# First adjacency tile issued ahead of the weights, bias sums in the third layer's bank, refitted filling lists

**Profiler page.** How to read it: one execution, slowest core, us unless ns; L and a number is a source line. 1 busy time by engine, 2 the same in 40 slices (tenths; PEclk the granted TensorE clock), 3 DMA queues, 4 the chain that set the end, 5 groups by cost and what they waited for, 6 DMA issues and landing times.

```text
span 466.0 us, 7902 instructions
## 1 busy us (share of the span) xinstructions
PE 430.5 (92%) x2414; PEld 356.9 (77%) x2414; DVE 373.4 (80%) x1049; ACT 327.9 (70%) x755; POOL 307.7 (66%) x267
## 2 busy tenths in 40 slices
PE   3388878899999999999999999999999999999996
PEld 3234657688888878888888788888887888888886
DVE  2357978798899898989799797979889797766753
ACT  1428967597777878698777868787777866666541
POOL 0427975988787886868777787878687875613221
PEclk9689989899999999999999999999999999999999
DMA  8999949958484857759584867869485305051351
GB/s 199 221 221 220 196 99 218 205 198 175 149 193 99 236 114 229 138 190 200 169 184 93 230 116 224 165 187 201 119 221 116 128 4 185 5 162 42 126 191 46
DMA packets 79637, 74.74 MB, mean 160 GB/s; under 512 B 10936, under 2 KB 73164, under 8 KB 79596
## 3 DMA queue, kind: packets, MB, share of 16 engines
q1 hardware_dynamic: 76866, 72.93, 64.7%
q10 hardware_dynamic: 2730, 1.32, 1.3%
HBM read 69.25 MB, written 4.98 MB: 159 GB/s over the span
## 4 chain that ended last, share of the span: by engine, by line
PE 54%; DVE 23%; DMA 9%; issue 6%; SPq 5%; ACT 1%; POOL 1%; ACTq 0%; POOLq 0%
PE bank L991 11%; PE bank L993 10%; PE bank L992 10%; PE bank L1092 10%; PE bank L1034 5%; DMA raw<-adj 5%; DVE h2e L616 4%; PE bank L1004 3%; DMA gate_all<-gate_rows 3%; DVE weight L663 3%; DVE gate_hi L669 3%; DVE adjT L552 2%; PE bank L1057 2%; DVE bn L594 2%; DVE x L587 2%
## 5 line engine op out<-in xcount | busy, mean ns | idle before, releaser
L440 POOL TENSOR_TENSOR adj_lo<-adjT,adj_hi 128x512 fp32r<-128x512 f32 x112 | 149.3, 1336 | 28.1 <-ACT adj_hi L786 28.0
L447 POOL TENSOR_TENSOR h1e_lo<-h1e,h1e_hi 128x512 fp32r<-128x512 f32 x48 | 62.3, 1298 | 67.5 <-ACT h1e L894 67.5
L1092 PE MATMUL bank<-e_sb,h2e 128*128 128x128 f32 x768 | 96.6, 276 | 4.4 <-DVE h2e L616 4.4
L1092 PEld LDWEIGHTS bank<-e_sb,h2e 128*128 128x128 f32 x768 | 93.0, 192 | 9.7 <-DVE h2e L616 6.5
L552 DVE STREAM_TRANSPOSE adjT<-raw 128x512 f32<-128x512 f32 x128 | 86.3, 689 | 13.6 <-POOL raw L416 8.7
L616 DVE SCALAR_TENSOR_TENSOR h2e<-bank,neg_eb,gate_all 128x512 f32<-128x512 f32 x96 | 69.3, 722 | 30.0 <-DMA gate_all<-gate_rows 22.2
L893 ACT ACTIVATE h1e_hi<-bank,bias_cols 128x512 fp32r<-128x512 f32 x96 | 65.5, 683 | 38.1 <-PE bank L993 37.9
L786 ACT ACTIVATE adj_hi<-adjT 128x512 fp32r<-128x512 f32 x112 | 68.2, 625 | 4.3 <-DVE adjT L552 4.3
L894 ACT ACTIVATE h1e<-bank,bias_cols 128x512 f32<-128x512 f32 x96 | 65.2, 679 | 0.0
L606 DVE TENSOR_TENSOR h1e_lo<-h1e,h1e_hi 128x512 fp32r<-128x512 f32 x48 | 44.8, 934 | 7.8 <-ACT h1e L894 7.3
L991 PE MATMUL bank<-adj_hi,xn_lo 128*128 128x512 f32 x112 | 46.9, 419 | 3.9 <-POOL adj_lo L440 3.9
(11 more groups left out here) (117 smaller groups left out, 812.5 us busy)
## 6 DMA issues: line engine op xcount, KB each, us to landing
raw<-adj SPq DMA_DIRECT2D x60, 512.0 KB, 9.6
gate_all<-gate_rows SPq DMA_DIRECT2D x48, 512.0 KB, 5.5
x<-x SPq DMA_DIRECT2D x16, 256.0 KB, 3.0
y_out<-y SPq DMA_DIRECT2D x16, 256.0 KB, 2.5
x_perm<-x SPq DMA_DIRECT2D x60, 64.0 KB, 2.1
raw<-adj ACTq DMA_DIRECT2D x4, 256.0 KB, 7.4
raw<-adj SPq DMA_DIRECT2D x4, 256.0 KB, 8.5
gate_rows<-gatesT SPq DMA_DIRECT2D x64, 12.0 KB
```

What stands on the lines that cost most here:

```text
L440: nc.gpsimd.tensor_tensor(adj_lo[:, n % SLOTS, :], adjT[:, n % RING, :], adj_hi[:, n % SLOTS, :].bitcast(F32), ALU.subtract).then_inc(s_ad ...
L447: nc.gpsimd.tensor_tensor(h1e_lo[:, e % 2, :], h1e[:, e % 2, :], h1e_hi[:, e % 2, :].bitcast(F32), ALU.subtract).then_inc(s_h1lo["pool"], 1)
L1092: last = mm(acc[:, n], h2e[:, e % 2, n], e3_sb[:, e, :], start=(e == 0 and k == 0), stop=False, skip_group_check=True)
```

**Old kernel.**

| what | value |
| --- | --- |
| time, median of 3 (lowest, highest) | 466.91 us (465.47, 467.14) |
| the profiled execution: its time, its span | 467.87 us, 466.0 us |
| busy: PE, DVE, ACT, POOL | 430.5, 373.4, 327.9, 307.7 us |
| PE busy in 0 to 20, 20 to 36, 36 to 58, 58 to 80 us | 6.26, 13.35, 18.11, 18.10 us |
| granted TensorE clock in the same stretches | 0.89, 0.82, 1.00, 0.92 |
| PE busy in 180 to 400 us, granted clock | 216.02 of 220 us, 1.00 |
| transfers in the first 60 us | 12.34 MB, mean 206 GB/s |

**Task.**

```python
def _L0_gnn_ref(x, adj, eps, W1, b1, W2, b2):
    aggregated = jnp.einsum('bnm,bmd->bnd', adj, x)
    h = (1.0 + eps) * x + aggregated
    h = jax.nn.relu(h @ W1 + b1)
    return h @ W2 + b2

def _L0_ffn_ref(features, ...):            # E = 6 experts, TOP_K = 2
    rh = relu(features @ router_w1 + router_b1)
    expert_logits = softmax(rh @ router_w2 + router_b2)
    top_w, top_i = jax.lax.top_k(expert_logits, TOP_K)
    routing_weights = softmax(top_w)
    h1 = relu(einsum('bsd,edh->bseh', features, expert_w1) + expert_b1)
    h2 = relu(einsum('bseh,ehf->bsef', h1, expert_w2) + expert_b2)
    expert_out = einsum('bsef,efo->bseo', h2, expert_w3) + expert_b3
    ...                                    # sum of the two chosen, weighted

x = x + _L0_gnn_ref(_layernorm(x), adj, ...)
x = x + _L0_ffn_ref(_layernorm(x), ...)
```

**Patch.** SyncE issues its half of the first adjacency tile (with the x it needs) right after eps and the first x, then W1, the small weights and rw1, then the x of the residual, the second adjacency tile, and the first two expert weights last. The bias sums and their turned form go to unused columns of `acc`, the third layer's bank; the wait for `c_stack` moves from the first `expert2` to the first `expert3`, and the three steps of this chain come later in the lists. The burst of identity matmuls at the start waits for eps in place of x, and has 18 matmuls instead of 16. The filling lists of GpSimd, VectorE, ScalarE and TensorE are put in another order: among others both parts of the first diagonal come ahead of the weight splits, and all weight splits ahead of the third tile's work. The loops and everything behind them stay.

```diff
--- before.py
+++ after.py
@@ -351,16 +351,15 @@
                 sp.dma_start(e3_sb[:, :, :], ew3.rearrange("e d h -> d e h")).then_inc(s_e3, 16)
 
             sp.dma_start(eps_col[:, :], eps.rearrange("(a n) -> a n", a=1).broadcast_to([P, 1])).then_inc(s_eps, 16)
+            load_x_perm(0)
+            reload_adj(0)
+            load_W1()
+            load_weights()
+            load_rw1()
             load_x(0)
-            load_x_perm(0)
+            reload_adj(1)
             load_e1()
-            load_W1()
-            load_x_perm(1)
-            load_weights()
             load_e2()
-            load_rw1()
-            reload_adj(0)
-            reload_adj(1)
             load_x_perm(2)
             load_x_perm(3)
             reload_adj(2)
@@ -466,20 +465,20 @@
             rsqrt1(0)
             add_diagonal(0, 0)
             rsqrt1(1)
+            add_diagonal(0, 1)
             weight_low(0)
-            add_diagonal(0, 1)
+            weight_low(1)
             add_b2(0)
             add_diagonal(1, 0)
             add_diagonal(1, 1)
-            weight_low(1)
+            rsqrt2(0)
+            weight_low(2)
+            weight_low(3)
             rsqrt1(2)
-            weight_low(2)
-            rsqrt2(0)
             xn_low(2)
             rsqrt1(3)
             add_diagonal(2, 1)
             add_diagonal(2, 0)
-            weight_low(3)
             adj_low(2, 0)
             add_b2(1)
             add_b2(2)
@@ -681,7 +680,7 @@
             def split_bias_terms():
                 dve.wait_ge(s_setup_pe, 2)
                 steps = Steps(dve, s_c, 0)
-                steps.then(TT(cT[:, :], z2[0][:, 0:E], eb3_col, ALU.add))
+                steps.then(TT(cT[:, :], acc[:, P:P + E], eb3_col, ALU.add))
                 steps.then(v_.tensor_copy(cT_hi[:, :], cT[:, :]))
                 TT(cT_stack[:, 2 * E:3 * E], cT[:, :], cT_hi[:, :].bitcast(F32), ALU.subtract)
                 v_.tensor_copy(cT_stack[:, 0:E], cT_hi[:, :].bitcast(F32))
@@ -689,7 +688,7 @@
 
             def copy_bias_terms():
                 dve.wait_ge(s_setup_pe, 3)
-                v_.tensor_copy(c_stack[:, :], z2[1][:, 0:P]).then_inc(s_c, 1)
+                v_.tensor_copy(c_stack[:, :], acc[:, 2 * P:3 * P]).then_inc(s_c, 1)
 
             dve.wait_ge(s_setup, SETUP)
             dve.wait_ge(s_ident, 3)
@@ -700,9 +699,9 @@
                              None, ALU.mult).then_inc(s_eye, 1)
 
             ln1_stats(0)
-            ln1_stats(1)
             transpose_adj(0, 0)
             transpose_adj(0, 1)
+            ln1_stats(1)
             transpose_adj(0, 2)
             transpose_adj(0, 3)
             transpose_adj(0, 4)
@@ -710,17 +709,17 @@
             transpose_adj(0, 6)
             transpose_adj(0, 7)
             h_lo(0)
-            ln1_stats(2)
             transpose_adj(1, 0)
-            ln1_stats(3)
             residual(0)
             ln2_stats(0)
             transpose_adj(1, 1)
             transpose_adj(1, 2)
             transpose_adj(1, 3)
             transpose_adj(1, 4)
+            ln1_stats(2)
             transpose_adj(1, 5)
             transpose_adj(1, 6)
+            ln1_stats(3)
             transpose_adj(1, 7)
             x_lo(0)
             transpose_adj(2, 0)
@@ -731,18 +730,18 @@
             transpose_adj(2, 4)
             h_lo(1)
             less_max(0)
-            split_bias_terms()
             top_two(0)
             transpose_adj(2, 5)
             gate_parts(0)
             turn_gates(0)
-            copy_bias_terms()
             transpose_adj(2, 6)
             h1_low(0, 1)
+            split_bias_terms()
             residual(1)
             ln2_stats(1)
             transpose_adj(2, 7)
             h1_low(0, 3)
+            copy_bias_terms()
 
             for i in range(0, NT + 1):
                 transpose_adj(i + 3, 0)
@@ -905,34 +904,34 @@
             load_x_quarters(act, 1, (0, 1))
             load_first_adj(act, (0, 1), 1)
             load_biases(act)
-            weight_high(0)
             moments1(0)
             offset1(0)
             norm1(0)
-            weight_high(1)
             moments1(1)
             offset1(1)
             norm1(1)
-            weight_high(2)
+            weight_high(0)
             h_hi(0)
+            weight_high(1)
             h1(0, 0)
             h1(0, 1)
+            moments2(0)
+            offset2(0)
+            norm2(0)
+            weight_high(2)
+            x_hi(0)
+            weight_high(3)
             moments1(2)
-            weight_high(3)
             offset1(2)
             norm1(2)
-            moments2(0)
             xn_high(2)
             moments1(3)
-            offset2(0)
-            norm2(0)
             offset1(3)
-            x_hi(0)
+            router_hidden(0)
             norm1(3)
-            adj_high(2, 0)
-            router_hidden(0)
             h_hi(1)
             xn_high(3)
+            adj_high(2, 0)
             adj_high(2, 1)
             expert_h1(0, 0)
             adj_high(2, 2)
@@ -1073,7 +1072,6 @@
             def expert2(t, e):
                 if t == 0:
                     if e == 0:
-                        pe.wait_ge(s_c, 4)
                         pe.wait_ge(s_wlo, 4)
                 if t * E + e >= 2:
                     pe.wait_ge(s_h2e, t * E + e - 1)
@@ -1085,8 +1083,11 @@
             @in_turn
             def expert3(t, e):
                 pe.wait_ge(s_h2e, t * E + e + 1)
-                if e == 0 and t >= 1:
-                    pe.wait_ge(s_fin, t)
+                if e == 0:
+                    if t == 0:
+                        pe.wait_ge(s_c, 4)
+                    else:
+                        pe.wait_ge(s_fin, t)
                 for k in range(KT):
                     n = slice(k * P, (k + 1) * P)
                     last = mm(acc[:, n], h2e[:, e % 2, n], e3_sb[:, e, :], start=(e == 0 and k == 0), stop=False,
@@ -1106,12 +1107,12 @@
                 pe.wait_ge(s_e3, 16)
                 pe.wait_ge(s_bias, 1)
                 for e in range(E):
-                    last = mm(z2[0][:, e:e + 1], e3_sb[:, e, :], eb2_col[:, e:e + 1], start=True, stop=True)
+                    last = mm(acc[:, P + e:P + e + 1], e3_sb[:, e, :], eb2_col[:, e:e + 1], start=True, stop=True)
                 last.then_inc(s_setup_pe, 1)
 
             def bias_terms_in_rows():
                 pe.wait_ge(s_c, 3)
-                nc.tensor.transpose(z2[1][:, 0:P], cT_stack[:, :], ident[:, :]).then_inc(s_setup_pe, 1)
+                nc.tensor.transpose(acc[:, 2 * P:3 * P], cT_stack[:, :], ident[:, :]).then_inc(s_setup_pe, 1)
 
             def biases_in_columns():
                 pe.wait_ge(s_brow, 16 * BIAS_LOADS)
@@ -1124,8 +1125,8 @@
                     mm(acc[:, 0:P], ident[:, :], ident[:, :], start=True, stop=True)
 
             pe.wait_ge(s_ident, 3)
-            pe.wait_ge(s_xp[0], 16 * Q)
-            keep_busy(16)
+            pe.wait_ge(s_eps, 16)
+            keep_busy(18)
             aggregate(0, 0)
             aggregate(0, 1)
             aggregate(0, 2)
@@ -1151,23 +1152,23 @@
             expert1(0, 0)
             expert1(0, 1)
             logits(0)
-            sum_biases()
             gin1(1, 0)
             aggregate(2, 0)
             aggregate(2, 1)
             gin1(1, 1)
-            bias_terms_in_rows()
             expert1(0, 2)
             gin2(1)
             expert2(0, 0)
             expert2(0, 1)
             expert1(0, 3)
+            sum_biases()
             aggregate(2, 2)
             aggregate(2, 3)
             expert1(0, 4)
             aggregate(2, 4)
             aggregate(2, 5)
             expert1(0, 5)
+            bias_terms_in_rows()
 
             for i in range(0, NT + 1):
                 aggregate(i + 2, 6)
```

**Outcome.** Slower: a run takes 1.6% more time than it did.

The changed kernel takes 474.12 us (median of 4, from 472.52 to 477.6), the kernel before 467.02 us (median of 4, from 465.47 to 469.5): a ratio of 1.0157, with a 95% interval from 1.0083 to 1.0231. It is slower, some 7 us where 4 us of gain were forecast. The profiled execution took 473.29 us, its span is 471.4 us.

The account below looks back on a forecast made before the run. TensorE was taken to be busy nearly all the time from about 90 us, so the end moves with its idle time in the filling. The 4 us at the stall gave 466.9 - 4 = 462.9 us, range 458.5 to 466.0.

Parts of the forecast that it names:

- a gain of 3 us near 66: TensorE's filling near 66 us: weight split out of GpSimd's way and 2.29 us `c_stack` wait off first expert2 gain 3 us.
- the stall at 86.00: TensorE's stall at 86.00 us, which hung on the fifth tile: with that tile issued at about 61, about 4 us earlier.
- The slower way that was named: Third-tile wait some 5 us, clock low for longer, fifth tile still landing at 82: 469 us; slower by over 0.5%: 0.08.

**Why the prediction failed.**

The main cause is the refitted filling lists of ScalarE and GpSimd. Put alone into the kernel before, they raised its time from 468.18 to 479.6 us, a ratio of 1.0224 (1.0171 to 1.0277), against 1.0157 (1.0083 to 1.0231) for the whole change. The chain behind the number: in these lists the first norm of the third tile (variance on ScalarE, power on GpSimd, offset, norm and high part on ScalarE, low part of the normed x on GpSimd) begins only behind the first tile's second norm on ScalarE and behind the splits of the second expert weight on both engines. In the kernel before it began ahead of both. The router's hidden layer of the first tile and the third tile's diagonal stand behind steps of the fourth tile's norm, as they did before, and so came late with it; the high part of the third tile's first adjacency block was moved behind the last of these steps on ScalarE. GpSimd's first power of that chain moved from 34.37 to 39.87 us, the low part of that adjacency block from 46.02 to 51.43, and TensorE waited 6.98 us for the hidden layer and 3.86 us for the second tile's `h_lo`, the low part of its aggregated rows. With the lists alone that power came at 45.88; the rest of the change, with the earlier first tile on whose norm the chain now hangs, brought it back by 6 us.

| kernel | GpSimd's power for tile 3 | `rhT` | first adjacency low part of tile 3 | `gin1(1, 0)` | ratio |
| --- | --- | --- | --- | --- | --- |
| before | 34.37 | 45.71 | 46.02 | 49.81 | 1 |
| changed | 39.87 | 47.63 | 51.43 | 54.07 | 1.0157 |
| changed, two ScalarE steps earlier | 40.17 | 39.43 | 50.65 | 53.30 | 1.0117 |
| changed, norm chain earlier | 36.66 | 44.26 | 48.07 | 50.71 | 1.0119 |
| changed, both | 36.78 | 41.42 | 46.76 | 49.82 | 1.0084 |
| before, with the two lists alone | 45.88 | 53.63 | 57.43 | 60.07 | 1.0224 |

The times are starts in us in each profiled execution; `rhT` is the router's hidden layer of the first tile, `gin1(1, 0)` the start of the second tile's first GNN layer on TensorE. The third and fourth row have the changed kernel with the hidden layer and the second tile's high part ahead of the third tile's offset on ScalarE, and with the third tile's norm ahead of the second expert weight's split on both engines. `gin1(1, 0)` follows the first adjacency low part of the third tile by 2.6 to 3.8 us in all six, since the second tile's `h_lo` stands behind a transpose in VectorE's list that needs this low part; it does not follow `rhT`.

Point by point:

- The first aggregation at 13 instead of 20.45 us, the first tile about 7 us earlier: right. It was 12.35, and the first tile's first GNN layer came 9.1 us earlier, at 22.68 instead of 31.75.
- Most of that does not last, because the transfers are saturated until about 57 us and the third and fourth adjacency tiles land near 42.9 and 58.6 again: the outcome came, the reason did not. GpSimd added both diagonals, at 46.74 and 63.51, without waiting for data. The transfers were not saturated: they stopped from about 41 to 47 us, when SyncE's next issue waited for that same norm chain. Neither diagonal shows a price for this pause. With the norm chain and the router's hidden layer put earlier, GpSimd did wait 1.69 us for the fourth tile's adjacency, until 60.54, off the chain that ended last.
- TensorE waits longer for the third tile's low parts, but a gain of 3 us near 66 is left, from the weight split taken out of GpSimd's way and from the 2.29 us wait for the bias terms (`c_stack`) taken off the first `expert2`: this is the step that failed, and with it the sign. The split was not taken out of the way, it was put ahead of the third tile's norm, and that norm's way back and forth between ScalarE and GpSimd was not followed through the new lists: the prediction timed the low parts by the data alone. The first adjacency low part came 5.4 us later instead of earlier. The wait for `c_stack` did leave the first `expert2`, but this came at 64.17 instead of 60.07, and the aggregation that stood at 68.37 before came at 75.74, 7.4 us later.
- The gates come earlier, the fifth tile is issued at about 61 instead of 64.81, and the stall at 86.00 moves forward by 4 us: this failed as well. The gates were turned at 64.62 instead of 59.53, late with the same chain, and the fifth tile was issued at 72.53, right behind the third tile's last transpose (71.82 to 72.50), ahead of which VectorE had waited 2.98 us for the bias sums. The stall itself, 1.79 us, is gone, and the profiled spans differ by 5.4 us (471.4 and 466.0) instead of 7.4.
- The slower way that was named, a longer wait for the third tile with a low clock behind it, 469 us, is the nearest to what happened, though it named no cause in the lists, and a slower end had been given a chance of 0.08. The wait was 10.8 instead of 5 us. The granted clock fell to 0.69 in 36 to 58 us, where it had been 1.00, and the three-pass matmuls behind the wait took 0.63 us each instead of 0.40. Twelve of them between 54.07 and 61.38 us, each starting about 0.2 us later behind the one before it than at a granted clock of 1.00, are 2.4 us at most, an estimate; part of that lies in waits for low parts anyway. The clock by itself was not tried.

What the other parts give and cost is less sure. With the third tile's norm chain and the router's hidden layer both put earlier, the kernel still takes 1.0084 (1.0044 to 1.0124) of the time before, with the bias sums issued early as well 1.0028 (1.0002 to 1.0055): not faster than the kernel before in either form. So the earlier first tile bought nothing measurable at the end in either; the new issue order with the old lists was not tried. That the late bias sums make up the difference between the two is possible but not shown: in the changed kernel VectorE waits 2.98 us for them ahead of the second tile's residual, but the residual put ahead of their split gave 1.0145 (1.0087 to 1.0203), no gain, with VectorE held for 2.48 us by the copy of the turned sums, and with the sums issued early TensorE still stalled for 2.58 us in that stretch.

ScalarE, VectorE and GpSimd took their lists in order in the changed kernel's trace: the router's sums were done at about 39 us, and ScalarE sat idle for 2.99 us ahead of 41.28 with the step that needed them further down its list. The Trainium skill says the same in "PSUM — Partial Sum Buffer", section "Engine vs sequencer instructions": the queues of ScalarE, VectorE and GpSimd are strictly first in, first out. The trace agrees, with a hidden layer at 47.63 us that ran at 39.43 once it was put ahead in the list.

**What to carry to other kernels.**

When hand-written lists are reordered, follow the longest chain that passes back and forth between two in-order engines step by step through both new lists; a step is as late as the latest thing ahead of it on either engine. Here one weight split (1.8 us on GpSimd, 0.8 us on ScalarE) and one step that waited for TensorE stood ahead of such a chain, and with both behind its start all of it came 3.2 to 3.4 us earlier. An earlier load is worth only what the next chain can take up: here the first tile came 8 us earlier, and the third tile's norm, which decides when TensorE goes on, came no earlier than in the kernel before in any form that was tried. And a wait that is removed at its first reader must be followed to the second: the two waits of 6.98 and 3.86 us became one of 10.87 us.

**What the runs showed of the hardware.**

Some small VectorE steps were stretched until the GpSimd step beside them ended. In the changed kernel with the norm chain, the router's hidden layer and the bias sums all put earlier, a cast of 128x6 took 1.06 us and ended at 64.65, where GpSimd's subtraction (62.89 to 64.62) ended, and a copy took 1.27 us and ended at 66.61, with GpSimd's next subtraction (65.28 to 66.58). The addition just before them, which reads a matmul bank, took 0.15 us at 63.40 beside the same GpSimd step. In the changed kernel, with GpSimd idle, VectorE's timeline has these steps at 0.17 us each:

```profile
69.47 0.17 DVE L684 CAST cT_hi<-cT 128x6 fp32r<-128x6 f32 x1
69.67 0.17 DVE L685 TENSOR_TENSOR cT_stack<-cT,cT_hi 128x6 f32<-128x6 f32 x1
69.76 0.17 DVE L686 COPY cT_stack<-cT_hi 128x6 f32<-128x6 f32 x1
```

The Trainium skill has this in "SBUF — State Buffer", section "Who interferes with whom": VectorE and GpSimd share a pair of ports, a copy or cast, or an operation with two inputs in SBUF, can need it, and the one that starts first keeps it for its whole instruction. The traces agree, 0.17 against 1.06 and 1.27 us. So the price of such a chain of tiny steps depends on what GpSimd does beside it.
